# Half tiles for the last one or two token blocks of each expert

**Profile.** One profiled execution on the slowest core, in us unless ns is written; L12 is line 12 of the kernel. 1 busy time (PEld: TensorE's weight loads), 2 busy tenths in 40 slices (PEclk: granted clock), 3 DMA queues, 4 the chain that ended last, 5 costly groups with the idle time before them and its releaser, 6 DMA issues.

```text
span 4683.5 us, 76050 instructions
## 1 busy us (share of the span) xinstructions
PE 4486.8 (96%) x26378; PEld 3472.8 (74%) x26379; DVE 1995.0 (43%) x3930; ACT 1679.4 (36%) x3184; POOL 696.5 (15%) x542
## 2 busy tenths in 40 slices
PE   8999979999999999997599999999999999999999
PEld 7788834444444544444599999999999999999998
DVE  5545446555665565664323222323232232323322
ACT  2222245555555555553223222323232232323222
POOL 0000011221222222222211100202111020201100
PEclk9999989999999999998799999999999999999999
DMA  6666564444444444442411211312112121311111
GB/s 216 191 208 217 181 168 132 143 130 143 139 141 142 138 136 132 138 140 74 150 35 32 81 36 32 83 38 81 35 33 81 36 85 29 92 27 32 35 27 31
DMA packets 264552, 470.84 MB, mean 101 GB/s; under 512 B 46151, under 2 KB 64967, under 8 KB 264520
## 3 DMA queue, kind: packets, MB, share of 16 engines
q1 hardware_dynamic: 221480, 349.33, 25.9%
q0 software_dynamic: 43040, 121.13, 10.1%
HBM read 276.23 MB, written 176.82 MB: 97 GB/s over the span
## 4 chain that ended last, share of the span: by engine, by line
PE 51%; DMA 0%; DVE 0%; issue 0%; SPq 0%; ACT 0%; POOL 0%; ACTq 0%; POOLq 0%; DVEq 0%
PE up_ps L1338 11%; PE up_ps L1340 11%; PE up_ps L1339 11%; PE down_ps L1352 6%; PE down_ps L1354 6%; PE down_ps L1353 5%; PE turn_m_ps L1322 1%; DMA rows<-pad 0%; DMA xg<-rows 0%; DMA ident_m<-in_ident_dram 0%; POOL out_dram L1178 0%; DVE up_lo L1280 0%; ACT L1220 0%; ACT up_hi L1220 0%; SPq L1141 0%
## 5 line engine op out<-in xcount | busy, mean ns | idle before, releaser
L1338 PE MATMUL up_ps<-xt_hi,up_hi 128*128 128x256 f32 x4416 | 1238.4, 280 | 5.5 <-DVE up_lo L1280 5.5
L1340 PE MATMUL up_ps<-xt_lo,up_hi 128*128 128x256 f32 x4416 | 1233.9, 279 | 0.0
L1339 PE MATMUL up_ps<-xt_hi,up_lo 128*128 128x256 f32 x4416 | 1233.6, 279 | 0.0
L768 DVE TENSOR_REDUCE m_cols<-smax_ps 128x1 f32<-128x512 f32 x1024 | 678.4, 684 | 593.0 <-PE smax_ps L918 580.3
L1338 PEld LDWEIGHTS up_ps<-xt_hi,up_hi 128*128 128x128 f32 x4416 | 830.1, 188 | 9.1 <-issue 5.9
L1340 PEld LDWEIGHTS up_ps<-xt_lo,up_hi 128*128 128x128 f32 x4416 | 831.5, 188 | 0.0
L1339 PEld LDWEIGHTS up_ps<-xt_hi,up_lo 128*128 128x128 f32 x4416 | 827.2, 187 | 3.2
L703 ACT ACTIVATE p_exp<-st_ps 128x512 f32<-128x512 f32 x1024 | 597.3, 598 | 633.8 <-PE st_ps L925 626.0
L1299 DVE TENSOR_TENSOR h_raw<-gated_half,up_ps 128x256 f32<-128x256 f32 x552 | 232.5, 421 | 1123.9 <-ACT gated_half L1239 1123.6
L1239 ACT ACTIVATE gated_half<-up_ps 128x256 f32<-128x256 f32 x552 | 211.5, 383 | 946.8 <-PE up_ps L1340 945.7
L1178 POOL DMA_INDIRECT out_dram<-y,id_u x138 | 214.4, 1554 | 2029.1 <-DVE y L1289 1986.1
(11 more groups left out here) (172 smaller groups left out, 5477.6 us busy)
## 6 DMA issues: line engine op xcount, KB each, us to landing
xg<-rows SPq DMA_DIRECT2D x70, 512.0 KB, 4.0
qst<-q_parts SPq DMA_DIRECT2D x128, 256.0 KB, 4.0
kst<-k_parts SPq DMA_DIRECT2D x128, 256.0 KB, 4.1
up_raw<-in_w_dram POOLq DMA_DIRECT2D x32, 1024.0 KB, 9.0
ctx_raw<-in_ctx_t_dram SPq DMA_DIRECT2D x16, 1024.0 KB, 6.6
x_tok<-in_x_dram SPq DMA_DIRECT2D x16, 1024.0 KB, 8.7
k_parts<-kst_hi SPq DMA_DIRECT2D x64, 256.0 KB, 6.1
k_parts<-kst_lo SPq DMA_DIRECT2D x64, 256.0 KB, 5.4
```

Source lines behind the costliest of these rows:

```text
L768: dve.tensor_reduce(m_cols[:, h % 2, kb:kb + 1], smax_ps[:, kb % 2, :], AX_X, ALU.max).then_inc(max_done, 1)
L1338: pe.matmul(out, up_hi[:, w, k, cols], xt_hi[:, k, :], start=(k == 0), stop=False)
L1339: pe.matmul(out, up_lo[:, w, k, cols], xt_hi[:, k, :], start=False, stop=False)
L1340: last = pe.matmul(out, up_hi[:, w, k, cols], xt_lo[:, k, :], start=False, stop=(k == KT - 1))
```

**Old kernel.**

| | us |
|---|---|
| time, median of 3 runs | 4688.13 (4686.29 to 4692.4) |
| the profiled execution's own time | 4685.17 |
| its span in the profile | 4683.5 |
| TensorE busy | 4486.8 (96%) |
| TensorE weight loads busy | 3472.8 (74%) |
| VectorE busy | 1995.0 (43%) |
| ScalarE busy | 1679.4 (36%) |
| GpSimd busy | 696.5 (15%) |

**Computes.**

```python
x = x + tanh(g_xattn) * attention(layernorm(x), ctx_1024, ...)
h = layernorm(x)
scores = softmax(h @ gate_w.T)                      # [8192, 8]
top_scores, sel = top_k(scores, 2)
...
x_sorted = h[tok_sorted]                            # 16384 rows, grouped by expert
y = (silu(x_sorted @ w1[e]) * (x_sorted @ w3[e])) @ w2[e]
out = zeros.at[tok_sorted].add(y * scores_sorted)
x = x + tanh(g_ffn) * out
```

**Patch.** A loop over half tiles of 128 tokens is set behind the loop over whole tiles. With ceil(rows / 128) = b blocks, an expert of more than two blocks runs (b - 1) >> 1 whole tiles, and then one half tile (b odd) or two (b even). In a half tile the up matmuls take 128 columns of tokens, and only one block goes through the down matmuls. ScalarE, VectorE and the transposes still work on full tiles. The rows' padding grows from one tile to two, and the load of ids and weights becomes one transfer per block.

```diff
@@ tile_loops
-                n = eng.value_load(tiles[0:1, bass.ds(e, 1)], min_val=1, max_val=MAX_TILES)
+                n = eng.value_load(whole_tiles[0:1, bass.ds(e, 1)], min_val=1, max_val=MAX_TILES)
                 with eng.Fori(0, n) as i:
-                    body(e, i, before + i)
+                    body(e, i * TILE, before + i, TB)
                 eng.reg_add(r, r, n)
+                before = eng.snap(r, min_val=0, max_val=ALL_TILES)
+                halves = eng.value_load(half_tiles[0:1, bass.ds(e, 1)], min_val=1, max_val=2)
+                with eng.Fori(0, halves) as i:
+                    body(e, n * TILE + i * P, before + i, 1)
+                eng.reg_add(r, r, halves)
...
@@ SyncE
-                sp.dma_start(rows[bass.ds(end, TILE), :].rearrange("(t p) d -> p t d", p=P), pad[:]).then_inc(pads_written, 16)
-                sp.wait_ge(pads_written, e * 16 + 16)
+                for n in range(2):
+                    sp.dma_start(rows[bass.ds(end + n * TILE, TILE), :].rearrange("(t p) d -> p t d", p=P), pad[:]).then_inc(pads_written, 16)
+                sp.wait_ge(pads_written, e * 32 + 32)
...
-                sp.dma_start(xg[:], rows[bass.ds(start, TILE), 0:D].rearrange("(t p) d -> p t d", p=P)).then_inc(xg_loaded, 16)
+                sp.dma_start(xg[:, 0:blocks, :], rows[bass.ds(start, blocks * P), 0:D].rearrange("(t p) d -> p t d", p=P)).then_inc(xg_loaded, 16)
...
-                sp.dma_start(id_weight[:], rows[bass.ds(start, TILE), bass.ds(e * 2 + D, 2)].rearrange("(t p) c -> p t c", p=P)).then_inc(id_loaded, 16)
+                for t in range(TB):
+                    src = rows[bass.ds(start + t * P, P), bass.ds(e * 2 + D, 2)] if t < blocks else pad_ids[:, t, :]
+                    sp.dma_start(id_weight[:, t, :], src).then_inc(id_loaded, 16)
...
@@ VectorE, numbers of tiles
-            dve.tensor_scalar(tiles_i[:, 1], tiles_i[:, 0], TILE.bit_length() - 1, None, ALU.arith_shift_right).then_inc(count_steps, 1)
+            dve.tensor_scalar(tiles_i[:, 1], tiles_i[:, 0], P.bit_length() - 1, None, ALU.arith_shift_right).then_inc(count_steps, 1)
...
+            dve.tensor_scalar(tiles_i[:, 3], tiles_i[:, 2], 1, None, ALU.arith_shift_right).then_inc(count_steps, 1)
...
+            dve.tensor_scalar(whole_tiles[:], tiles_i[:, 3], 1, None, ALU.max).then_inc(count_steps, 1)
+            dve.tensor_scalar(tiles_i[:, 4], tiles_i[:, 2], 1, None, ALU.bitwise_and).then_inc(count_steps, 1)
...
+            dve.tensor_scalar(half_tiles[:], tiles_i[:, 4], 1, None, ALU.add).then_inc(count_steps, 1)
...
@@ TensorE, one tile
+                    rows_in = slice(0, blocks * P)
                     for w in range(2):
-                        out = up_ps[:, m % RING, w, :]
+                        out = up_ps[:, m % RING, w, rows_in]
                         for k in range(KT):
-                            pe.matmul(out, up_hi[:, w, k, cols], xt_hi[:, k, :], start=(k == 0), stop=False)
-                            pe.matmul(out, up_lo[:, w, k, cols], xt_hi[:, k, :], start=False, stop=False)
-                            last = pe.matmul(out, up_hi[:, w, k, cols], xt_lo[:, k, :], start=False, stop=(k == KT - 1))
+                            pe.matmul(out, up_hi[:, w, k, cols], xt_hi[:, k, rows_in], start=(k == 0), stop=False)
+                            pe.matmul(out, up_lo[:, w, k, cols], xt_hi[:, k, rows_in], start=False, stop=False)
+                            last = pe.matmul(out, up_hi[:, w, k, cols], xt_lo[:, k, rows_in], start=False, stop=(k == KT - 1))
                     last.then_inc(up_done, 1)
                 turn(f + 1)
-                for t in range(TB):
-
-                    pe.wait_ge(y_made, f * TB + (t + 1))
+                for t in range(blocks):
+
+                    pe.wait_ge(y_made, f * TB + (t + 1 if t + 1 < blocks else TB))
...
-                    last.then_inc(down_done, 1)
+                    last.then_inc(down_done, 1 if t + 1 < blocks else TB - t)
```

More of the change, by code:

```diff
@@ L1037, in run_experts @@
     CH = 4
-    MAX_TILES = (CAP - TILE) // TILE
-    ALL_TILES = E * MAX_TILES
+    MAX_TILES = (CAP - 2 * TILE) // TILE
+    ALL_TILES = E * (MAX_TILES + 2)
+    SIZED = 11
     with ExitStack() as ctx:
@@ L1072, in run_experts @@
         row_end = sb("row_end", [1, E], I32)
-        tiles_i = sb("tiles_i", [1, 2, E], I32)
-        tiles = sb("tiles", [1, E], I32)
+        tiles_i = sb("tiles_i", [1, 5, E], I32)
+        whole_tiles = sb("whole_tiles", [1, E], I32)
+        half_tiles = sb("half_tiles", [1, E], I32)
         pad = sb("pad", [P, TB, RW])
@@ L1141, in _, with tile @@
                 sp.dma_start(dst[:], src).then_inc(setup_loaded, 16)
-            sp.dma_start(id_weight[:], pad_ids).then_inc(id_loaded, 16)
-            sp.wait_ge(count_steps, 7)
+            for t in range(TB):
+                sp.dma_start(id_weight[:, t, :], pad_ids[:, t, :]).then_inc(id_loaded, 16)
+            sp.wait_ge(count_steps, SIZED)
             def expert(e, f):
-                end = sp.value_load(row_end[0:1, bass.ds(e, 1)], min_val=0, max_val=E * CAP - TILE)
-                sp.dma_start(rows[bass.ds(end, TILE), :].rearrange("(t p) d -> p t d", p=P), pad[:]).then_inc(pads_written, 16)
-                sp.wait_ge(pads_written, e * 16 + 16)
+                end = sp.value_load(row_end[0:1, bass.ds(e, 1)], min_val=0, max_val=E * CAP - 2 * TILE)
+                for n in range(2):
+                    sp.dma_start(rows[bass.ds(end + n * TILE, TILE), :].rearrange("(t p) d -> p t d", p=P), pad[:]).then_inc(pads_written, 16)
+                sp.wait_ge(pads_written, e * 32 + 32)
                 sp.sem_inc(pads_seen, 1)
-            def tile(e, i, f):
-                start = e * CAP + i * TILE
+            def tile(e, offset, f, blocks):
+                start = e * CAP + offset
                 sp.wait_ge(turned, f * 2 + 2)
-                sp.dma_start(xg[:], rows[bass.ds(start, TILE), 0:D].rearrange("(t p) d -> p t d", p=P)).then_inc(xg_loaded, 16)
+                sp.dma_start(xg[:, 0:blocks, :], rows[bass.ds(start, blocks * P), 0:D].rearrange("(t p) d -> p t d", p=P)).then_inc(xg_loaded, 16)
                 sp.wait_ge(y_made, f * TB + TB)
-                sp.dma_start(id_weight[:], rows[bass.ds(start, TILE), bass.ds(e * 2 + D, 2)].rearrange("(t p) c -> p t c", p=P)).then_inc(id_loaded, 16)
+                for t in range(TB):
+                    src = rows[bass.ds(start + t * P, P), bass.ds(e * 2 + D, 2)] if t < blocks else pad_ids[:, t, :]
+                    sp.dma_start(id_weight[:, t, :], src).then_inc(id_loaded, 16)
             total = tile_loops(sp, tile, expert)
@@ L1171, in _, with tile @@
             pool.sem_inc(y_sent, 2)
-            pool.wait_ge(count_steps, 7)
-            def tile(e, i, f):
+            pool.wait_ge(count_steps, SIZED)
+            def tile(e, offset, f, blocks):
                 for t in range(TB):
@@ L1202, in _ @@
         def _(act):
-            act.wait_ge(count_steps, 7)
+            act.wait_ge(count_steps, SIZED)
             def turn_hi(f):
@@ L1257, in _ @@
             dve.wait_ge(count_steps, 3)
-            dve.tensor_scalar(count_step[:, 1], count_step[:, 0], float(TILE - 1), None, ALU.add).then_inc(count_steps, 1)
+            dve.tensor_scalar(count_step[:, 1], count_step[:, 0], -1.0, None, ALU.add).then_inc(count_steps, 1)
             dve.wait_ge(count_steps, 4)
@@ L1261, in _ @@
             dve.wait_ge(count_steps, 5)
-            dve.tensor_scalar(tiles_i[:, 1], tiles_i[:, 0], TILE.bit_length() - 1, None, ALU.arith_shift_right).then_inc(count_steps, 1)
+            dve.tensor_scalar(tiles_i[:, 1], tiles_i[:, 0], P.bit_length() - 1, None, ALU.arith_shift_right).then_inc(count_steps, 1)
             dve.wait_ge(count_steps, 6)
-            dve.tensor_scalar(tiles[:], tiles_i[:, 1], 1, None, ALU.max).then_inc(count_steps, 1)
+            dve.tensor_scalar(tiles_i[:, 2], tiles_i[:, 1], 0, None, ALU.max).then_inc(count_steps, 1)
             dve.wait_ge(count_steps, 7)
+            dve.tensor_scalar(tiles_i[:, 3], tiles_i[:, 2], 1, None, ALU.arith_shift_right).then_inc(count_steps, 1)
+            dve.wait_ge(count_steps, 8)
+            dve.tensor_scalar(whole_tiles[:], tiles_i[:, 3], 1, None, ALU.max).then_inc(count_steps, 1)
+            dve.tensor_scalar(tiles_i[:, 4], tiles_i[:, 2], 1, None, ALU.bitwise_and).then_inc(count_steps, 1)
+            dve.wait_ge(count_steps, 10)
+            dve.tensor_scalar(half_tiles[:], tiles_i[:, 4], 1, None, ALU.add).then_inc(count_steps, 1)
+            dve.wait_ge(count_steps, SIZED)
             def turn_lo(f):
@@ L1282, in weigh_before @@
             def weigh_before(f):
-                dve.wait_ge(id_loaded, f * 16 + 16)
+                dve.wait_ge(id_loaded, f * 32 + 32)
                 dve.wait_ge(y_sent, f + 1)
@@ L1306, in _ @@
             dve.memset(down_ps[:], 0.0).then_inc(count_steps, 1)
-            dve.wait_ge(count_steps, 8)
+            dve.wait_ge(count_steps, SIZED + 1)
```

(4 more changed lines are left out.)

**Effect.** New time over old: 1.0026, so close to no change.

| | before | after |
|---|---|---|
| time, median of 12 runs (us) | 4688.36 (4679.81 to 4696.37) | 4700.05 (4690.81 to 4709.72) |
| ratio, 95% interval | | 1.0026 (1.0017 to 1.0036) |
| profiled execution, its span (us) | 4685.17, 4683.5 | 4695.02, 4693.4 |
| tiles: whole, half | 69, 0 | 61, 10 |
| TensorE busy in the span | 96% | 96% |

The change made the kernel slower: by the ratio 0.26%, between the medians 11.7 us. The numbers of tiles come from the groups of TensorE's matmuls (count, busy us, mean ns, idle before); they answer to the earlier trace rows, where the 4416 weight loads of one of the three kinds of up matmul show 69 whole tiles.

A forecast was written before the change was run, and what follows sets the result against it. TensorE alone was taken to set the time; savings of odd and losses of even experts summed to -7 or +20 us (+13 or +42 with slower loads), plus a few us for conversion. Likeliest 4700 us, range 4600 to 4755 us.

The forecast's parts named there:

- The pace of the up matmuls is bounded by the weight load: Half tiles' up matmuls: loading 128 weight columns holds them at 0.107 us, or 0.118, so a half tile takes 27.0 us.
- The strongest way to end not slower: Half tiles' up matmuls: loads hide fully, 0.059 us apart, half tile 17.8 us; with six odd experts about 99 us less.
- About six experts with an odd number of blocks: Experts' tiles: 1280 padding rows ask for about six odd experts, five nearly as likely; odd saves 7.6 us, even loses 19.4.
- the sum for six odd experts: Tiles of all experts: -46 + 39 = -7 us with loads at 0.107 us, +13 us at 0.118.
- Less time to convert the next expert's weights: Passage between experts: shorter down matmuls leave less time for converting weights, worth a few us in all.
- The sums for five or six odd experts: Tiles of all experts: six odd -7 us, five odd +20 us; with loads at 0.118 us, +13 and +42 us.
- The forecast of slower by over 0.2%: Whole kernel: chance 0.56 of slower by over 0.2%, against 0.22 within 0.2% and 0.22 faster by over 0.2%.

**Why the prediction was right.**

The main cause of the outcome: a half tile is nearly as long as a whole one, 27.9 us instead of 34.7, because its 192 up matmuls still load a full weight tile each and run at the pace of that load, 0.1117 us apart instead of 0.1177. The ten half tiles that replace eight whole ones therefore take 1.4 us more in all, although only 132 of the 138 blocks of 128 rows are left to compute. What makes the kernel measurably slower, by 11.7 us, is that half tiles stand at the end of each expert: with them behind each expert's first whole tile instead, and the same tiles otherwise, the kernel took 4692.02 us, 1.0004 (0.9995 to 1.0013) of the kernel before. At the end of an expert they cost seven stops of TensorE of 0.86 us each, while the next expert's weights are converted, and 2.6 us behind the last matmul.

- *The pace of the up matmuls is bounded by the weight load at about 0.107 us, or 0.118.* Right. It is 0.1117 us with 128 columns of tokens, 0.1115 with 64, and 0.060 with 128 columns of tokens and half the weight columns (and so half the rows of the result), all at a granted clock of 1.00. Giving the half tiles all 256 columns made each of them 1.2 us longer, 12.0 us in all. The Trainium skill, in TensorE: Matmul & The Clock Gate, section LDWEIGHTS (loading the stationary operand), states that a load takes as many ns as it has weight columns divided by 1.2, however many rows it has; 128 columns come to 107 ns, an estimate from that formula. The 0.1117 us of these traces agree with it within 5%. The Trainium skill, on the same page, section Back-to-back issue gap, gives about 81 ns as the sustained pace with 128 columns; with the fp32r matmuls of these runs it is 112, and the measurement decides.
- *The strongest way to end not slower: loads hide fully, up matmuls 0.059 us apart, 4590 us.* It did not happen. That pace (0.060) came only where each up matmul of a half tile loaded half the weight columns.
- *About six experts with an odd number of blocks, which get one half tile; the two others get two.* Right: 10 half tiles for 8 experts make six odd and two even. An odd expert saves 34.7 - 27.9 = 6.8 us (7.6 forecast), an even one loses 2 x 27.9 - 34.7 = 21.1 (19.4 forecast): -41 + 42 = +1.4 us, inside the -7 to +13 us of the sum for six odd experts.
- *Less time to convert the next expert's weights, worth a few us.* Right, though the size was left loose. Behind the transposes of the last half tile 5.6 us of down matmuls cover a chain that takes longer: ScalarE's copies of the transposes, a table load of 1.28 us, the first conversions, and VectorE's low parts. TensorE stops for 0.86 us before each of seven experts, 6.0 us in all, and the whole tiles behind these stops take 0.7 us more in all.
- *Not in the sum:* the end. With a half tile last, two results are weighted and sent behind the last matmul instead of one, 2.6 us. With 0.4 us in the first tile of the stage, where the granted clock is still rising, the sum is 1.4 + 6.0 + 0.7 + 2.6 + 0.4 = 11.1 us. The stage of the profiled executions grew by just that, from 2414.3 to 2425.4 us, and between the medians lie 11.7.

So the mechanism was foreseen, but that the likeliest time of 4700 us met 4700.05 this closely is luck. The sums for five or six odd experts went from -7 to +42 us; the tiles came to +1.4, near the low end; the stops, for which a few us were allowed, and the end, which had no term, made up for it. The forecast of slower by over 0.2%, at a chance of 0.56, came true at 0.26%, but the interval (1.0017 to 1.0036) reaches below 0.2%. Why the whole tiles behind the stops differ, 33.95 to 35.27 us, was not tried.

**What to carry to other kernels.**

A matmul that loads new weights each time has a floor at the load's pace; before cutting its columns, read whether the pace with the present columns is already near that floor (here 0.1177 against 0.1117 us), since at the floor fewer columns save almost nothing in these matmuls, and each added tile brings all its loads again. Where tiles of different length follow one another, the short one does not belong in front of work that hides behind it (conversions for the next stage, the last results), nor where the clock has yet to rise. The padding that a finer grain removes is to be weighed by how many short tiles it makes: here six saved 41 us and two pairs lost 42.

**What the runs showed of the hardware that was not expected.**

The granted clock of TensorE fell while TensorE was never seen to wait: when the up matmuls of the half tiles streamed 64 columns each, the profile shows TensorE busy all the time from 3490 to 3570 us and no wait from 2300 us on, and yet the clock went from 1.00 to 0.50 (2.4 to 1.2 GHz) about 4.7 us into the half tile shown, the pace went from 0.1115 to 0.2133 us, and the kernel took 4879.75 us in its one run although it streamed fewer columns than the changed one. With 128 columns per matmul the clock held at 1.00 once there, but with such a half tile at the start of the stage it stayed at 0.50 from the first up matmul (2271.67 us) until past 2310 us; with a whole tile first it reached 1.00 by 2290 us. What in these streams makes the difference to the clock was not tried.
